# Graph attention over 8,192 nodes: seven key chunks instead of five, with x loaded in even steps

**Profiler page.** One profiled execution on the slowest core, in us unless ns is written; L12 is line 12 of the kernel. 1 busy time (PEld: TensorE's weight loads), 2 busy tenths in 40 slices (PEclk: granted clock), 3 DMA queues, 4 the chain that ended last, 5 costly groups with the idle time before them and its releaser, 6 DMA issues.

```text
span 145.1 us, 3087 instructions; the slowest of 8 cores (144.2 to 145.1 us)
## 1 busy us (share of the span) xinstructions
PE 131.5 (91%) x1102; PEld 128.0 (88%) x1102; DVE 117.6 (81%) x294; ACT 99.4 (68%) x178; POOL 20.0 (14%) x19
## 2 busy tenths in 40 slices
PE   6797999999999969999999999999999999996630
PEld 6786999899999969999999999999999999995510
DVE  0539996999895999998967888989599999964572
ACT  3059963989667387896777747899999865124452
POOL 2000000001400000679300000248400000000000
PEclk9999999999999999999999999999999999999955
DMA  3999999999999999999999999999999980000112
GB/s 98 240 303 296 369 315 338 334 347 320 339 337 268 322 313 356 343 310 334 338 329 349 335 269 312 335 323 367 334 325 348 346 278 25 0 0 0 41 36 72
DMA packets 12543, 38.61 MB, mean 266 GB/s; under 512 B 1392, under 2 KB 2288, under 8 KB 12528
## 3 DMA queue, kind: packets, MB, share of 16 engines
q1 hardware_dynamic: 12384, 38.15, 80.7%
q10 hardware_dynamic: 144, 0.26, 0.5%
HBM read 37.88 MB, written 0.52 MB: 265 GB/s over the span
## 4 chain that ended last, share of the span: by engine, by line
DMA 58%; DVE 16%; issue 7%; SPq 6%; ACT 6%; PE 4%; DVEq 0%; ACTq 0%
DMA adj<-adjT 58%; DVE wts L464 9%; ACT mask L315 4%; SPq L244 3%; SPq L257 3%; PE acc_b L665 2%; PE acc_a L738 1%; DVE z_all L545 1%; DVE z_all L531 1%; DVE x_all L559 1%; ACT z_all L332 1%; DVE stats L583 1%; DVE x_all L568 1%; ACT x_all L366 1%; PE acc_a L728 1%
## 5 line engine op out<-in xcount | busy, mean ns | idle before, releaser
L315 ACT ACTIVATE mask<-adj 128x1024 bf16<-128x1024 int32 (+1 forms) x65 | 66.8, 1033 | 21.5 <-DMA adj<-adjT 21.0
L456 DVE SCALAR_TENSOR_TENSOR wts<-r_ps,u,mask 128x1024 f32<-128x1024 f32 (+1 forms) x50 | 60.7, 1237 | 8.3 <-ACT mask L315 7.4
L665 PE MATMUL acc_b<-z_all,wts 128*128 128x129 f32 x576 | 66.2, 275 | 0.2 <-DVE wts L464 0.2
L665 PEld LDWEIGHTS acc_b<-z_all,wts 128*128 128x128 f32 x576 | 65.2, 192 | 0.4 <-issue 0.3
L665 PE MATMUL acc_a<-z_all,wts 128*128 128x129 f32 x448 | 52.8, 276 | 2.9 <-DVE wts L456 2.8
L665 PEld LDWEIGHTS acc_a<-z_all,wts 128*128 128x128 f32 x448 | 51.1, 192 | 4.3 <-issue 3.2
L332 ACT ACTIVATE z_all<-x_all,z_all 128x128 f32<-128x128 f32 x64 | 24.0, 387 | 0.0
L464 DVE SCALAR_TENSOR_TENSOR wts<-r_ps,u,mask 128x512 f32<-128x512 f32 x32 | 21.7, 744 | 1.9 <-ACT mask L315 1.5
L291 POOL TENSOR_TENSOR x_acc<-x_acc,x_all 128x1024 f32<-128x1024 f32 x6 | 14.2, 2371 | 48.5 <-DVE wts L456 48.2
L434 DVE SCALAR_TENSOR_TENSOR dot<-x_all,k_key 128x128 f32<-128x128 f32 x64 | 14.6, 285 | 0.0
L291 POOL TENSOR_TENSOR x_acc<-x_all 128x1024 f32<-128x1024 f32 x1 | 2.4, 2364 | 33.9 <-DVE wts L456 33.9
(11 more groups left out here) (65 smaller groups left out, 59.2 us busy)
## 6 DMA issues: line engine op xcount, KB each, us to landing
adj<-adjT SPq DMA_DIRECT2D x64, 512.0 KB, 17.4
x_all<-x SPq DMA_DIRECT2D x15, 256.0 KB, 16.5
out<-x_all SPq DMA_DIRECT2D x3, 128.0 KB, 1.8
x_all<-x ACTq DMA_DIRECT2D x1, 256.0 KB, 3.8
out<-x_all SPq DMA_DIRECT2D x2, 64.0 KB, 1.7
wa_t<-WTa SPq DMA_DIRECT2D x1, 65.0 KB, 3.6
w_in<-W SPq DMA_DIRECT2D x1, 64.0 KB, 18.1
```

The costliest lines, as they stand in the source:

```text
L315: return nc.scalar.activation(mask[:, i % MASK_SLOTS, lo:hi], adj[:, i % ADJ_SLOTS, lo:hi], ACT.Relu, scale=OPEN)
L456: return nc.vector.scalar_tensor_tensor(out=wts[:, i % W_SLOTS, lo:hi], in0=r[:, lo:hi], scalar=u[:, i:i + 1], in1=mask[:, i % MASK_SLOTS, ...
L665: return nc.tensor.matmul(acc(c, t), lhs, z_all[:, j, :], start=j == START[c] and place(c, t)[2] == 0, stop=j == END[c] - 1, skip_group_ch ...
```

**Starting point.**

| | before |
|---|---|
| time, median of 3 runs | 147.76 us (147.29 to 147.87) |
| the profiled execution's own time | 146.98 us |
| its span on the slowest core | 145.1 us |
| TensorE products, busy | 131.5 us (91%) |
| VectorE, busy | 117.6 us (81%) |
| ScalarE, busy | 99.4 us (68%) |
| GpSimd, busy | 20.0 us (14%) |
| product instructions (576 + 448) for 64 blocks | 1,024 |
| DMA, share of its 16 engines' span | 81.6% |
| small VectorE steps of a chunk end: f_arg, u_arg, b_arg, sk_max | 0.16, 0.22, 0.23, 0.2 us |

**Computes.**

```python
Wh = h @ W
s_key = Wh @ a1
s_qry = Wh @ a2
e = jax.nn.leaky_relu(s_qry[:, None] + s_key[None, :], negative_slope=0.2)
scores = jnp.where(adj > 0, e, NEG_INF)
attention = jax.nn.softmax(scores, axis=1)
h_prime = attention @ Wh
x = _layernorm(x + jax.nn.elu(h_prime), axis=-1)
```

**Modification.** The 64 blocks are cut into chunks of 8, 8, 8, 8, 8, 8 and 16 blocks, where they were of 8, 8, 12, 20 and 16. Each chunk of eight has two pieces of x, asked for in two consecutive steps, about a chunk ahead; the merges come three steps behind the end of a chunk, not four, and the steps of scoring, spreading, exponents and of GpSimd's sums of x are set anew.

```diff
-CHUNKS = [T, 8, 12, 20, 16]
+CHUNKS = [T, 8, 8, 8, 8, 8, 16]
...
-X_PIECES += [(2, 4 * k, 4 * k + 4, (8, 10, 11)[k]) for k in range(3)]
-X_PIECES += [(3, 4 * k, 4 * k + 4, (15, 17, 18, 20, 21)[k]) for k in range(5)]
-X_PIECES += [(4, 4 * k, 4 * k + 4, (34, 36, 38, 40)[k]) for k in range(4)]
+X_PIECES += [(c, 4 * k, 4 * k + 4, 8 * c - 6 + k) for c in range(2, 6) for k in range(2)]
+X_PIECES += [(6, 4 * k, 4 * k + 4, (38, 39, 41, 42)[k]) for k in range(4)]
 DOT_SLOTS = 4
-MERGE_LAG = 4
+MERGE_LAG = 3
...
-SCORE_AFTER = {4: [2], 5: [3], 8: [4], 10: [5], 11: [6], 16: [7], 18: [8], 19: [9], 21: [10], 22: [11],
-               36: [12], 38: [13], 40: [14], 42: [15]}
-ARGS_AFTER = {6: 1, 14: 2, 25: 3, 45: 4}
-X_MEAN_AFTER = 50
-BASE_AFTER = 53
+SCORE_AFTER = {4: [2], 5: [3], 11: [4], 12: [5], 19: [6], 20: [7], 27: [8], 28: [9], 35: [10], 36: [11],
+               40: [12], 41: [13], 43: [14], 44: [15]}
+ARGS_AFTER = {6: 1, 14: 2, 22: 3, 30: 4, 38: 5, 46: 6}
+
+SUM_AFTER = {1: 7, 2: 15, 3: 23, 4: 31, 5: 42, 6: 47, 7: 49}
+X_MEAN_AFTER = 52
+BASE_AFTER = 55
 MERGE_AFTER = {END[c] + MERGE_LAG - 1: c for c in range(1, NC - 1)}
 
-SUM_AFTER = {1: 12, 2: 23, 3: 26, 4: 28, 5: 30, 6: 43, 7: 46}
-
-SPREAD_AFTER = {5: 1, 12: 2, 23: 3, 43: 4}
+SPREAD_AFTER = {5: 1, 12: 2, 20: 3, 28: 4, 36: 5, 44: 6}
```

**After the run.** New time over old: 1.0046, so close to no change.

With 16 runs of each kernel the changed one takes 148.15 us and the one before 147.70 us (medians). The medians are 0.45 us apart; the ratio, which leaves out the few runs in the chip's slower state, is 1.0046 with a 95% interval of 1.0029 to 1.0063, which makes 0.7 us slower (0.4 to 0.9 us). The span of the profiled execution went from 145.1 to 146.2 us on the slowest core.

A forecast was written before the change was run, and what follows sets the result against it. TensorE was taken to set the pace, with VectorE short of room where the chunk ends fall. An added 5.2 us less 3 to 4 us of removed starvation and waits gave about 1.5 us more: 149.3 us, between 146.7 and 151.6.

The forecast's parts named there:

- The lost 1.8 us: TensorE between 50 and 60 us: 17 instructions lost while VectorE makes weights and scores x, 1.8 us that can be won.
- 3 to 4 us off the price: Starvation and waits for masks that the even loading of x removes, 3 to 4 us subtracted from the added 5.2 us.
- The price of 5.2 us: Two more chunk ends, each a merge, a reduction and four small VectorE steps, about 2.6 us: 5.2 us in all.
- a surplus of 7.2 us: Blocks 8 to 47: VectorE's work of 76.8 us against 69.6 us of products; the surplus before was 2.0 us.
- The prediction's 1.5 us: Whole kernel: about 1.5 us more expected, after subtracting 3 to 4 us from the added 5.2 us.
- The tightest place: Steps 40 to 44: the last scores, four pieces with a merge among them, fall where it is tightest; no size given.
- The way to the other side: Added merges run in VectorE's idle gaps of 60 to 100 us, 1.8 us returns: 146.0 us; faster by over 0.5%: 0.25.

**Why the prediction was right in direction and wrong in size.**

**What set the outcome.** Slower by 0.7 us is the price of work added where VectorE has almost no idle time left. Behind the weights of step 42 it now idles for 1.08 of the 36.5 us until its last weights, and the kernel ends 18 us behind those, as before. The change puts 2.16 us more work into this stretch: the merge of the chunk that ends at block 40 (1.40 us) and one more scored piece of x (0.9 us). The stretch grew by 0.7 us. With that merge cut to single columns, and GpSimd's sum of x moved away so that it could not fill the gap, the time was 0.999 of the kernel before (0.997 to 1.001); with the sum moved alone it was 1.005 (1.003 to 1.007). So the merge there is worth the whole slowdown; the scored piece was not taken out by itself.

**The lost 1.8 us come back: right, and worth nothing.** The prediction said that even scoring and loading of x would mend TensorE's hole between 50 and 60 us, and it took 3 to 4 us off the price for this and for waits that go. The hole went: 92 instructions there, not 75, and TensorE began block 28 at 64.4 us, not 67.1. But step 42's weights were done at 91.2 us, against 90.8 us before. They wait for their mask, and the mask for its adj (ScalarE idled for 1.91 us ahead of it). Cutting the three merges after steps 18, 26 and 34 left those weights at 91.1 us and the time at 1.005 of before: much of the work saved up to there turned into waits for masks. That the pace of adj sets this moment is read from those waits. A run with half of two blocks' adj not loaded, meant to show it, took little DMA time out (292 GB/s in the 10 us around it, not 338); it brought the masks 0.5 to 0.7 us sooner and the time to 1.006 of before, so this part is not settled.

**The price of 5.2 us, counted over blocks 8 to 47: this step failed.** The prediction added up all of VectorE's work over forty blocks, made a surplus of 7.2 us over TensorE's products (76.8 against 69.6 us, and 71.6 before), and took 3 to 4 us of removed starvation off the added 5.2 us. There was no such surplus. VectorE's busy time over those blocks was 64.8 us before and 68.7 us after, 3.9 us more and not 5.2, and below the 69.6 us both times. The sum counted overlapping instructions twice, above all in scoring: a piece takes 0.92 us, not 1.24 us. Over the whole span VectorE's busy time grew by 4.1 us (117.6 to 121.7). About half of this, 1.9 us, stood ahead of the end of step 42's weights, where it cost nothing: without the three earlier merges the time was 1.005 of before, like that of the change itself. What counted was the 2.16 us behind it, of which 1.4 us went into idle time that the kernel before had in that stretch (2.47 us of idle time became 1.08 us). The rest, 0.77 us on the slowest cores, is what the stretch grew by. The prediction's 1.5 us was the difference of two large terms, neither of which stood on the path; that its sign came out right is luck as far as that sum goes.

**The tightest place: right.** The prediction named the four last scored pieces, with a merge among them, as the tightest place, but gave it no price of its own. The new hole of TensorE is there: 73 of 92 instructions between 90 and 100 us.

**The way to the other side: half right.** It said that the added merges would run in VectorE's idle gaps and the 1.8 us come back whole, which would have given 146.0 us. The earlier merges did run in such gaps; the last one found too little. Put after step 40 instead, it still did: step 42's weights came 0.5 us later, the next scoring step ran into GpSimd's sum, and the time was 1.006 of before.

**What stays open.** In the profiles step 42's weights are 0.4 us later than before though the same bytes of x and adj had been asked for by then. With one profile of each this may be chance: kernels that differ from the changed one only behind that step, or in when the sum runs, gave 91.0 to 91.4 us, the kernel before 90.8 us. Nor is it known whether a schedule with seven chunks can be faster. Asking for and scoring the last x two or three steps sooner took 1.2 us out of the late stretch and put 1.6 us in front of it. The merge after step 40 together with the sum moved away, which leaves nothing out, was not run.

**What to carry to other kernels.**

Before adding up an engine's extra work, find the step from which it has no idle time until the end: extra work ahead of that step may be free, and extra work behind it counts once it has filled the idle time that is left there (here 1.4 of 2.16 us). Do not add up two rows of a profile whose instructions overlap in time; read the busy time of the stretch instead. A stall that goes early in a stream is worth nothing if a later step waits for something that comes no sooner. And when a cost is cut and the time stays, look in the trace for what stretched in its place before calling the cost free.

**What the runs showed of the hardware.**

A scoring step of VectorE (128x128, both tensors in SBUF) that met GpSimd's sum (128x1024, 2.36 us) took 0.99 to 1.58 us instead of 0.28 us, on all eight cores of two kernels. Whenever it began, it ended 0.15 us behind the sum's end, so it was held up by the sum and not merely slowed. The weights, which read one input from PSUM, kept their 1.28 us under the same sum. The Trainium skill, in "SBUF — State Buffer", section "Who interferes with whom", says that a VectorE instruction with two SBUF inputs contends with a GpSimd instruction that reads SBUF. The traces agree (1.13 us, not 0.28 us, for the step that met the sum).

Transfers of half the bytes did not free half the time. With two 512 KB blocks of adj cut to 256 KB each, the rate between 70 and 80 us was 276 to 298 GB/s on the eight cores, against 331 to 343 GB/s, and the DMA engines were about as busy (0.96 to 1.00, against 1.00 to 1.02).
